# Adjacency rows of the last two tiles and a feed-forward weight issued without waiting for gathers

## The chip, the cores and the metric

The kernel runs on 8 cores of one Trainium2 chip. Every core computes 512 of the 4096 output rows by itself; nothing is exchanged between cores. The metric is device time in microseconds of the slowest core.

## The reference

One layer of a graph attention network with 8 heads of 32, then a feed-forward block. The adjacency matrix holds about two ones in each row of 4096.

```python
mask = adj.astype(float32) + eye(n)                     # adj: 4096 x 4096 int32, sparse
q, k, v = (h @ Wq.T + bq), (h @ Wk.T + bk), (h @ Wv.T + bv)   # h: 4096 x 256, 8 heads of 32
scores = einsum('nhd,mhd->hnm', q, k) / sqrt(32)
scores = where(mask == 0, -1e9, scores)
ctx = einsum('hnm,mhd->nhd', softmax(scores), v).reshape(n, 256)
h1 = layer_norm(h + ctx @ Wo.T + bo, ln1_g, ln1_b)
ff = relu(h1 @ W1.T + b1) @ W2.T + b2                   # W1: 1024 x 256
out = layer_norm(h1 + ff, ln2_g, ln2_b)
```

## The kernel before

A core takes its 512 rows in T = 4 tiles of 128. For a tile, VectorE searches the 4096 columns of adjacency for ones, in two halves of 2048 (`find`, L685; a half is 128 rows of 8 KB, 1,024 KB in all); ScalarE sums the squares of each half as a count for checking (`square`, L507). From the positions found, `keys`, `prefix` (L930), `pairs`, `list` (L936) and `index` (L733) make a list of at most NB x 128 = 384 pairs of row and neighbour, in NB = 3 blocks of 128. GpSimd then gathers the neighbours' rows of x, 1 KB each, one indirect DMA for each block (`gather`, L454; entries past the end of the list move nothing). TensorE turns the gathered rows (`turn`, L959), projects them to keys and values (`kv`, L973) and spreads the queries to the pairs (`qx`, L952). The score of a pair is a product on GpSimd (`prod`, L429) and a sum on VectorE (`sum`, L743); on the way GpSimd also makes the low parts of split numbers (`x_lo`, L421; `q_lo`, L415). Scores are placed back by row (`score`, `back`), the softmax is made, and the context (`ctx`), the output projection (`wo`), the norm and the feed-forward block (`ff1`, L1039, with w1; `ff2`, with w2) follow. If a row has too many ones a dense second path would run; with these inputs it does not.

The order of steps on every engine is written out by hand in four lists at the top (L34 to L66), and each engine takes its steps strictly in that order, waiting on semaphores. On TensorE, for the part that matters here:

```
... qkv:2 spread_T:0 qx:0.0 turn:0.0 turn:0.1 qx:0.1 qx:0.2 prefix:1 kv:0.0 list:1 turn:0.2
qkv:3 kv:0.1 turn:1.0 kv:0.2 qx:1.0 kv:1.0 qx:1.1 back:0 turn:1.1 ... turn:1.2 ...
```

`turn:1.0` is block 0 of tile 1. On GpSimd: `... prod:0.0 gather:1.0 gather:1.1 x_lo:0.2 gather:1.2 prod:0.1 x_lo:1.0 q_lo:1 prod:0.2 ...`, and on VectorE: `... find:2.0 sum:0.1 find:2.1 sum:0.2 score:0 ...`.

Nearly all loads are issued by SyncE (SP), in the order of its program: wqkv, xT, the adjacency rows of tiles 0 and 1, wo, the core's rows of x, the tail rows (norm and bias rows broadcast to all partitions), then the rows of tiles 2 and 3, w1, w2, and at the end the stores. All of them are in one queue (q1 in the profile). The gathers use another queue (q0, software), two small loads of ScalarE a third (q10: the 256 KB of query and key biases, then 10 KB of columns). All queues use the same 16 DMA engines. The adjacency buffer has room for all four tiles. w2 is put over the first half of tile 1, so it waits until three halves have been searched and summed. The profile calls w1 `w`, and the buffer for gathered rows `work`.

Of the kernel before, what the change touches and what calls it, by code (L numbers as in the profile page):

```python
# [18 lines left out]
NB = 3  # L19
# [49 lines left out]
def build(nc, x, xT, xT_all, x_own, adj, wqkvT, woT, w1T, w2T, qk_rows, tail_rows, cols, out):  # L69
    N, D = x.shape  # L70
    ROWS = x_own.shape[0]
    T = ROWS // P
# [15 lines left out]
    with ctx:  # L88
# [3 lines left out]
        def sem(name):  # L92
            return ctx.enter_context(nc.semaphore(name))
# [153 lines left out]
        gathered = [[sem(f"gathered{t}_{k}") for k in range(NB)] for t in range(T)]  # L247
# [62 lines left out]
        @block.sync  # L310
        def _(sp):
            sp.dma_start(wqkv[:, :, :], wqkvT).then_inc(wqkv_in, 16)
            sp.dma_start(xTs[:, :, :], xT).then_inc(xT_in, 16)
            def load_rows(t):
                for b in range(2):
                    i = 2 * t + b
                    sp.dma_start(adjb[:, i * UW:i * UW + HALF], adj[t * P:(t + 1) * P, b * HALF:(b + 1) * HALF]).then_inc(adj_in[i], 16)

            load_rows(0)
            load_rows(1)  # L320
            sp.dma_start(wo[:, :, :], woT).then_inc(wo_in, 16)
            sp.dma_start(xr[:, :, :], x_own.rearrange("(t p) d -> p t d", p=P)).then_inc(xr_in, 16)
            sp.dma_start(tail_b[:, :], tail_rows.partition_broadcast(P)).then_inc(tail_in, 16)
            for t in range(2, T):
                sp.wait_ge(gathered[t - 2][NB - 1], 16)
                load_rows(t)
            sp.wait_ge(gathered[T - 2][NB - 1], 16)
            sp.dma_start(w1[:, :, :], w1T).then_inc(w1_in, 16)
            sp.wait_ge(found, 3)
            sp.wait_ge(squared, 3)  # L330
            sp.dma_start(w2, w2T).then_inc(w2_in, 16)

            def store(v):
                sp.wait_ge(out_ready, v + 1)
                t = v % T
                sp.dma_start(out[t * P:(t + 1) * P, :], ob[v % 2][:, :]).then_inc(out_stored[v % 2], 16)

            for v in range(T):
                store(v)
            for i in range(2):  # L340
                sp.wait_ge(out_stored[i], 16 * T // 2)
            sp.wait_ge(flag_ready, 1)
            nf = sp.value_load(flag[0:1, 0:1], min_val=0, max_val=1)
            with sp.If(nf > 0):
                sp.dma_start(wqkv[:, :, :], wqkvT).then_inc(wqkv_in, 16)
                for c in range(NCH):
                    if c > 0:
                        sp.wait_ge(f_kv, c)
                    sp.dma_start(fxT, xT_all[:, :, c * CH:(c + 1) * CH]).then_inc(f_x, 16)
                for t in range(T):  # L350
                    if t > 0:
                        sp.wait_ge(f_mask_free, t)
                    sp.dma_start(fadj, adj[t * P:(t + 1) * P, :]).then_inc(f_adj, 16)
                    store(T + t)
                for i in range(2):
                    sp.wait_ge(out_stored[i], 16 * T)

        @block.gpsimd
        def _(pool):
# [103 lines left out]
            def bias_b2(_):  # L463

                pool.wait_ge(tail_in, 16)
                st.mark(nc.gpsimd.tensor_tensor(b2_b, b2_b, n1_b, ALU.add))
                st.wait()
# [26 lines left out]
        def _(act):  # L494
# [20 lines left out]
            def wkv_hi_(_):  # L515
                act.wait_ge(wqkv_in, 16)
                nc.scalar.copy(wkv_hi[:, :, :], wqkv[:, :, D:3 * D]).then_inc(wkv_hi_ready, 1)
# [135 lines left out]
        def _(dve):  # L653
# [189 lines left out]
            def flags(_):  # L843

                st.mark(nc.vector.tensor_tensor(over[:, :], off[:, :], cnt[:, :], ALU.add))
                st.mark(nc.vector.tensor_scalar(found_hits[:, :], raw[:, :, :].rearrange("p t s -> p (t s)"), float(HALF), None, ALU.is_lt))
                st.wait()
                st.mark(nc.vector.tensor_reduce(hits[:, :], found_hits[:, :].rearrange("p (i s) -> p i s", s=FOUND), AX, ALU.add))
                st.wait()
                dve.wait_ge(squared, 2 * T)  # L850
                nc.vector.tensor_tensor(bad[:, 0:2 * T], sq[:, :], hits[:, :], ALU.not_equal).then_inc(bad_ready, 1)
                nc.vector.tensor_scalar(bad[:, 2 * T:3 * T], over[:, :], float(PAIRS), None, ALU.is_gt).then_inc(bad_ready, 1)
# [312 lines left out]
```

## Time and profile before

| | us |
|---|---|
| median of three timed runs | 141.35 |
| the three runs | 139.91 to 141.56 |
| spans of the 8 cores in the profiled execution | 134.0 to 137.1 |
| longest span (core 2) | 137.1 |
| median of the cores of die 0, of die 1 | 136.8, 136.0 |
| DVE, PE busy (core 1, the one of the printed page) | 87.0, 96.2 |
| bytes moved by the DMA engines of that core | 15.37 MB |

The span of a core runs from its first to its last instruction; the time contains what lies around it too. For the profiled execution itself only the spans are known. Busy times say little here, as the engines wait for each other by turns; what is read is when a step started, and what ended the idle time before it (in brackets at the end of a row).

### The profile page before, as it was taken

Reading aid. Unit: us, or ns where it says so; the run is one execution under the profiler, and the core shown is the slowest. Engines: PE = TensorE matmul, PEld = TensorE weight load, DVE = VectorE, ACT = ScalarE, POOL = GpSimd, SP = SyncE. Lnnn points to the kernel's source line nnn. Section 1 sums busy time; section 2 is a strip of 40 time slices with the busy share of each in tenths; the row PEclk is TensorE's granted clock in tenths of the full one; section 3 lists DMA queues with packets and bytes.
Section 4 is the critical chain, followed back from the end, with each engine's and each line's share of the span. In section 5 each row is a group of like instructions: output and inputs, shape, how many; then the busy total and the mean of one; then the engine's idle time right before and its main releaser. Section 6 shows DMA issues by size and latency. Waiting matters only on the chain.

```text
span 136.8 us, 1786 instructions; the slowest of 8 cores (134.0 to 137.1 us)
## 1 busy us (share of the span) xinstructions
PE 96.2 (70%) x498; PEld 75.0 (55%) x498; DVE 87.0 (64%) x222; ACT 73.6 (54%) x180; POOL 72.6 (53%) x95
## 2 busy tenths in 40 slices
PE   0008781794996648798797795699979899795900
PEld 0004340454764436576676784457969698694800
DVE  1000799798993998959998869993694526004460
ACT  3000797006396845776491995542756947749410
POOL 7200098087659956558556589870352720389520
PEclk9999998568699998569999999856999999999985
DMA  4989999723983595002893020000000000001111
GB/s 91 226 266 362 326 334 285 260 52 66 357 225 76 132 323 168 0 19 59 232 247 134 5 66 3 0 0 0 0 5 0 2 0 0 5 0 38 38 43 50
DMA packets 3998, 15.37 MB, mean 112 GB/s; under 512 B 787, under 2 KB 1811, under 8 KB 2704
## 3 DMA queue, kind: packets, MB, share of 16 engines
q1 hardware_dynamic: 3120, 13.89, 33.6%
q0 software_dynamic: 576, 1.04, 2.9%
q10 hardware_dynamic: 288, 0.27, 0.8%
q8 instruction: 6, 0.10, 0.3%
q14 instruction: 8, 0.07, 0.2%
HBM read 15.21 MB, written 0.52 MB: 115 GB/s over the span
## 4 chain that ended last, share of the span: by engine, by line
DVE 34%; PE 32%; DMA 11%; issue 10%; POOL 5%; ACT 4%; SPq 1%; DVEq 0%; POOLq 0%; ACTq 0%
DMA adjb<-in_adj 11%; PE ps L1005 8%; PE ps L1039 7%; DVE raw L685 7%; PE ps L1051 7%; PE ps L973 4%; POOL work L454 4%; DVE less L767 3%; PE ps L936 2%; DVE work L790 2%; DVE scr L748 2%; DVE spread L720 2%; PE ps L952 2%; DVE placed L752 2%; DVE hitv L694 1%
## 5 line engine op out<-in xcount | busy, mean ns | idle before, releaser
L922 PE MATMUL ps<-wqkv,xTs 128*128 128x512 f32 (+1 forms) x32 | 16.1, 664 | 11.8 <-DMA xTs<-in_xT 10.8
L507 ACT ACTIVATE work<-adjb 128x2048 uint8<-128x2048 int32 x8 | 15.4, 1921 | 10.5 <-DMA adjb<-in_adj 10.4
L685 DVE FIND_INDEX8 raw<-ones,adjb 128x8 uint32<-128x2056 int32 x8 | 18.3, 2293 | 0.0
L922 PEld LDWEIGHTS ps<-wqkv,xTs 128*128 128x128 f32 x32 | 7.9, 259 | 19.0 <-issue 16.8
L454 POOL DMA_INDIRECT work<-in_x,idx x12 | 12.4, 1030 | 10.2 <-DVE idx L733 8.2
L1039 PE MATMUL ps<-h1T,w 128*128 128x128 f32 x128 | 16.0, 278 | 0.8 <-ACT h1T L581 0.8
L1039 PEld LDWEIGHTS ps<-h1T,w 128*128 128x128 f32 x128 | 14.9, 192 | 1.1 <-ACT h1T L581 1.1
L396 POOL TENSOR_TENSOR hid_lo<-xTs,hid_hi 128x512 fp32r<-128x512 f32 x6 | 7.6, 1274 | 9.8 <-ACT hid_hi L594 9.8
L973 PE MATMUL ps<-wkv_hi,xgT_hi 128*128 128x512 f32 x24 | 9.3, 473 | 3.0 <-issue 2.7
L560 ACT COPY work<-ps 128x512 f32<-128x512 f32 x12 | 6.9, 587 | 7.7 <-PE ps L973 7.6
L1051 PE MATMUL ps<-w_hi,hid_hi 128*128 128x256 f32 x32 | 9.5, 298 | 1.8 <-DVE wqkv L826 1.8
L590 ACT ACTIVATE xTs<-ps,col 128x128 f32<-128x128 f32 x32 | 9.1, 372 | 2.3 <-PE ps L1051 2.0
L402 POOL TENSOR_TENSOR QB<-QB,work 128x256 f32<-128x256 f32 x4 | 2.9, 732 | 13.1 <-ACT Vs L528 13.1
L1005 PE MATMUL ps<-work,rows_of 128*128 128x264 f32 x24 | 9.3, 535 | 0.2
L421 POOL TENSOR_TENSOR xgT_lo<-work,xgT_hi 128x256 fp32r<-128x256 f32 x9 | 6.7, 749 | 5.2 <-ACT work L554 5.1
L429 POOL TENSOR_TENSOR work<-work 128x256 f32<-128x256 f32 x9 | 6.9, 767 | 4.7 <-ACT work L560 4.2
L685 DVE MATCH_VALUE_LOAD raw<-ones,adjb 128x8 f32 x8 | 0.7, 85 | 13.3 <-DMA adjb<-in_adj 13.3
L1051 PE MATMUL ps<-w_hi,hid_lo 128*128 128x256 f32 x32 | 9.0, 281 | 0.0
L1051 PE MATMUL ps<-w_lo,hid_hi 128*128 128x256 f32 x32 | 9.0, 281 | 0.0
L389 POOL TENSOR_TENSOR w_lo<-adjb,w_hi 128x512 fp32r<-128x512 f32 x4 | 5.3, 1316 | 6.7 <-ACT w_hi L522 6.7
L973 PE MATMUL ps<-wkv_lo,xgT_hi 128*128 128x512 f32 x24 | 8.5, 442 | 0.0
L973 PE MATMUL ps<-wkv_hi,xgT_lo 128*128 128x512 f32 x24 | 7.9, 414 | 0.0
(134 smaller groups left out, 252.8 us busy)
## 6 DMA issues: line engine op xcount, KB each, us to landing
adjb<-in_adj SPq DMA_DIRECT2D x8, 1024.0 KB, 10.3
w<-in_w1T SPq DMA_DIRECT2D x1, 1024.0 KB, 6.4
adjb<-in_w2T SPq DMA_DIRECT2D x1, 1024.0 KB, 9.3
wqkv<-in_wqkvT SPq DMA_DIRECT2D x1, 768.0 KB, 7.6
tail_b<-in_tail_rows SPq DMA_DIRECT2D x1, 768.0 KB, 19.9
xTs<-in_xT SPq DMA_DIRECT2D x1, 512.0 KB, 9.4
xr<-in_x_own SPq DMA_DIRECT2D x1, 512.0 KB, 18.6
out_rows<-ob SPq DMA_DIRECT2D x4, 128.0 KB, 1.9
```

The costliest lines, as they stand in the source:

```text
L396: nc.gpsimd.tensor_tensor(hid_lo[:, c, :], hid[:, c, :], hid_hi[:, c, :].bitcast(F32), ALU.subtract).then_inc(hid_lo_ready[0], 1)
L429: nc.gpsimd.tensor_tensor(prod[:, k, :], kvs[:, t % 2, k, 0:D], qe[:, t % 2, k, 0:D], ALU.mult).then_inc(prod_ready, 1)
L454: pool.indirect_dma_start(out=xg[:, t % 2, k, :], out_offset=None, in_=x[:, :], in_offset=bass.IndirectOffsetOnAxis(ap=idx[:, t, k:k + 1], ...
L507: nc.scalar.activation(junk, adjb[:, i * UW:i * UW + HALF], ACT.Square, accum_out=sq[:, i:i + 1]).then_inc(squared, 1)
L560: nc.scalar.copy(kvs[:, t % 2, k, :], src).then_inc(ring_read, 1)
L590: ins = nc.scalar.activation(hid[:, u * U + c, :], src[:, c * P:(c + 1) * P], ACT.Relu, bias=b1_c[:, u * U + c:u * U + c + 1])
L685: nc.vector.max_index(raw[:, t, b * FOUND:(b + 1) * FOUND], ones8[:, :], adjb[:, i * UW:(i + 1) * UW]).then_inc(found, 1)
L922: ins = nc.tensor.matmul(dst, xTs[:, k, t * P:(t + 1) * P], wqkv[:, k, c0:c1], start=(k == 0), stop=(k == KD - 1))
L973: ins = nc.tensor.matmul(dst, a[:, i % 2, c, :], w[:, c, :], start=(n == 0), stop=(n == len(parts) - 1))
L1005: ins = nc.tensor.matmul(ctx_p[:, 0:QBW], ident[:, :] if k == NB else rows_of[:, t % 2, k, :].bitcast(F32), weighed_v[:, t % 2, k, :], sta ...
L1039: ins = nc.tensor.matmul(dst[:, i * P:(i + 1) * P], w1[:, k, c * P:(c + 1) * P], h1T[:, k, :], start=(k == 0), stop=(k == KD - 1))
L1051: ins = nc.tensor.matmul(ff2_p[:, 0:D], h[:, c, :], w[:, c, :], start=(c == 0 and n == 0), stop=(c == KF - 1 and n == 2))
```

## The change

SP no longer waits for gathers. Before, it issued the adjacency rows of tile 2 after the last gather of tile 0 had landed, those of tile 3 after the last gather of tile 1, and w1 after the last gather of tile 2 (T - 2). After the change these five DMAs follow the tail rows at once. The two waits ahead of w2 stay, as does the order of all DMAs.

```diff
             sp.dma_start(tail_b[:, :], tail_rows.partition_broadcast(P)).then_inc(tail_in, 16)
             for t in range(2, T):
-                sp.wait_ge(gathered[t - 2][NB - 1], 16)
                 load_rows(t)
-            sp.wait_ge(gathered[T - 2][NB - 1], 16)
             sp.dma_start(w1[:, :, :], w1T).then_inc(w1_in, 16)
             sp.wait_ge(found, 3)
             sp.wait_ge(squared, 3)
             sp.dma_start(w2, w2T).then_inc(w2_in, 16)
```

## Rows read from the trace of the kernel before

**Rows 1.** Cores: span and mean granted TensorE clock.
```profile
core 2: 137.1 us, clock 0.900
```
**Rows 2.** Waits of core 2: us in total, times, longest.
```profile
DVE raw L685 <- DMA adjb<-in_adj: 14.4, 2, 13.7
```
**Rows 3.** Timeline of VectorE on core 2 (start, us, operation), last row core 0.
```profile
18.05 0.09 DVE L685 MATCH_VALUE_LOAD raw<-ones,adjb 128x8 f32 x1 [0.71 <-DMA adjb<-in_adj]
...
27.83 2.29 DVE L685 FIND_INDEX8 raw<-ones,adjb 128x8 uint32<-128x2056 int32 x1
...
35.69 0.49 DVE L716 TENSOR_SCALAR work<-work,ps,cnt 128x384 f32<-128x384 f32 x1 [0.44 <-PE ps L930]
...
48.80 0.40 DVE L743 TENSOR_REDUCE sums<-work 128x8 f32<-128x256 f32 x1
...
40.33 0.09 DVE L685 MATCH_VALUE_LOAD raw<-ones,adjb 128x8 f32 x1 [0.52 <-DMA adjb<-in_adj]
```
**Rows 4.** Timeline of TensorE on core 2, last row core 1.
```profile
33.93 0.60 PE L959 MATMUL ps<-ident,work 128*128 128x128 f32 x4
...
44.42 0.38 PE L959 MATMUL ps<-ident,work 128*128 128x128 f32 x2
...
74.49 2.03 PE L1039 MATMUL ps<-h1T,w 128*128 128x128 f32 x16
...
43.03 0.44 PE L959 MATMUL ps<-ident,work 128*128 128x128 f32 x2 [1.05 <-DMA work<-in_x,idx]
```
**Rows 5.** Timeline of GpSimd on core 2.
```profile
28.20 1.18 POOL L454 DMA_INDIRECT work<-in_x,idx  x1 [4.00 <-DVE idx L733]
29.68 1.00 POOL L454 DMA_INDIRECT work<-in_x,idx  x1 [0.30 <-issue]
...
41.10 1.04 POOL L454 DMA_INDIRECT work<-in_x,idx  x1 [0.82 <-DVE idx L733]
...
46.10 0.73 POOL L421 TENSOR_TENSOR xgT_lo<-work,xgT_hi 128x256 fp32r<-128x256 f32 x1
...
47.48 0.73 POOL L429 TENSOR_TENSOR work<-work 128x256 f32<-128x256 f32 x1
```
**Rows 6.** Timeline of SP's DMA issues on core 2.
```profile
8.39 0.97 SPq L323 DMA_DIRECT2D tail_b<-in_tail_rows  x1
33.87 15.02 SPq L317 DMA_DIRECT2D adjb<-in_adj  x4
```
**Rows 7.** DMA queues and issues of core 2 (KB each, us to landing).
```profile
q0 software_dynamic: 576, 1.13, 3.0%
...
tail_b<-in_tail_rows SPq DMA_DIRECT2D x1, 768.0 KB, 20.6
...
work<-in_qk_rows ACTq DMA_DIRECT2D x1, 256.0 KB, 8.5
...
col<-in_cols ACTq DMA_DIRECT2D x1, 10.0 KB, 10.9
```
**Rows 8.** DMA queues of core 2 from 12 to 20 us, then 2 to 7.
```profile
DMA packets 372, 2.72 MB, mean 340 GB/s; under 512 B 40, under 2 KB 40, under 8 KB 40
...
q1 hardware_dynamic: 372, 2.72, 100.2%
...
q1 hardware_dynamic: 108, 0.66, 71.2%
q10 hardware_dynamic: 98, 0.20, 18.4%
```
**Rows 9.** Gathers issued at 28.20 and 29.68 (core 2), 39.42 (core 0).
```profile
work<-in_x,idx POOLq DMA_INDIRECT x1, 3.1
...
work<-in_x,idx POOLq DMA_INDIRECT x1, 2.8
...
work<-in_x,idx POOLq DMA_INDIRECT x1, 4.0
```
**Rows 10.** Timeline of ScalarE on core 2.
```profile
45.36 0.39 ACT L554 COPY work<-ps 128x256 f32<-128x256 f32 x1
```

## The prediction

> **What bounds the kernel now.** I read the cores first: core 2 has the longest span, 137.1 us [rows 1], against a median of 141.35 us over three timed runs, so some 4.25 us lie outside the span; all sums below are made on core 2's span and the 4.25 us are carried along. Next came the waits on DMA, since the change moves only loads. DVE waited for adjacency rows twice, 14.4 us in all with one wait of 13.7 us, the start of the kernel [rows 2]. That leaves 0.7 us for the other wait, and it is the second half of tile 0 at 18.05 us, which the change does not touch [rows 3]: on this core no find on tiles 2 and 3 waits for its rows. Core 0 alone waits there, 0.52 us [rows 3]. The first feed-forward matmul has no wait ahead of it either [rows 4]. So nothing that sets the end waits for the loads that the change issues earlier: the time that they spend behind a wait on SP is free. What the loads share is the 16 DMA engines, and there the gathers are on the path: POOL issues tile 0's first two gathers at 28.20 and 29.68 us, tile 1's first at 41.10 us [rows 5], and PE's transposes of them stand in TensorE's one fixed order, ahead of prefix 1, whose result DVE already waits 0.44 us for [rows 3, 4].
>
> **What the change moves.** It removes three waits from SP and adds no instruction. SP finishes its first group with the tail rows, begun at 8.39 us and 0.97 us long; it issued tile 2's rows only at 33.87 us, when the last gather of tile 0 had landed [rows 6]. Now the four halves of tiles 2 and 3, then w1, follow at once, at about 1 us each as the last issue shows, so by some 15 us. Behind them the w2 load still waits for the third find and the third square; tile 1's first find begins near 28 us and takes 2.29 us [rows 3], so w2 is queued near 30 us, before w1 is through, and no gap opens in front of it. Its target, tile 1's first half, is free by then because the wait stays.
>
> On the queue these are six transfers of 1,024 KB, 6.29 MB, behind the tail rows, which land at 8.39 + 20.6 = 29.0 us [rows 6, 7]. In a stretch in which the engines are full, a core moves 340 GB/s [rows 8], so the burst takes 6.29 / 0.340 = 18.5 us and ends near 47.5 us. Loads ahead of it in the same queue keep their place; I charge them nothing. Before, gathers of tile 0 had the DMA engines to themselves and tile 1's met the end of tile 2's rows. Now both sets run wholly inside the burst, and those of tiles 2 and 3 stay outside it.
>
> **Cost of a gather in the burst.** A full stretch shows 372 packets of the SP queue, 40 of them small, at 100.2% of 16 engines over 8 us: 1.002 x 128 / 332 = 0.386 us for one 8 KB row [rows 8]. The gathers made 576 packets in 12 gathers [rows 7], 48 each, 3 on each engine. How two queues share an engine is seen at the start: between 2 and 7 us the ScalarE queue passed 98 packets while SP's passed 108 [rows 8], nearly one for one. The 10 KB of columns, issued right behind the 256 KB of biases on that queue, needed 10.9 us to land where those took 8.5 us [rows 7]: at least 2.4 us for 9 packets on each engine (8 rows and the completion), 0.27 us each, which is less than one large packet of the other queue. So a gather pays three turns, 3 x 0.386 = 1.2 us more. The bounds: nothing, if its packets fit into idle moments, and 2.4 us, if two rows pass per turn. The nearest direct row is core 0's first gather of tile 1, which met the end of tile 2's rows and took 4.0 us, where gathers without company took 3.1 and 2.8 [rows 9], so 0.9 to 1.2 us for a part of its flight. I take 1.2 us.
>
> The Trainium skill (DMA: Bandwidth & Descriptors, Queues, rings and completion order) says that an engine takes turns between queues packet by packet. The one-for-one count above agrees. It also calls 9 to 17 descriptors typical of one packet; where a load's packets were that long, the sum would be that of the last rival below, and the same count speaks against it.
>
> **Where 1.2 us goes.** Tile 0: the first gather lands at 28.20 + 3.1 = 31.3 us, now 32.5; the second lay at 29.68 + 2.8 = 32.5 us, and now comes behind the first in its ring: one gather's own service there is 1.2 us and some 0.5 us for two 4 KB packets (the half of an 8 KB row's 0.386 us each, and the completion), 1.7 us, so 34.2 us. PE's four transposes start at 33.93 us [rows 4], the second gather's pair after half of their 0.60 us, so needed at about 34.2: cost 0, and 0 to 2.2 us over the bounds. The third gather lands later still, but its transposes stand after kv 0.0 and prefix 1, with over 3 us to spare by the same count.
>
> Tile 1: the first gather is issued at 41.10 us and has the same 2.8 us row, so 43.9 us; its transposes start at 44.42 us, slack 0.5 us. On core 1 the slack is gone: PE waited 1.05 us there [rows 4]. Then it passes ACT's copies, done at 45.74 us [rows 10], before POOL's x_lo at 46.10 us (slack 0.36), POOL's product for pair block 2, done at 48.20 us, and DVE's sum at 48.80 us, which stands behind a find in any case (slack 0.6) [rows 3, 5]. Together 1.4 us on core 2 and about 1.0 us on cores without the first slack. So 1.2 us is nearly swallowed: 0 to 0.2 us left, 1.0 us at the upper bound. The second gather's transposes stand behind back 0 in PE's order, which needs that same sum, so they have microseconds to spare.
>
> On the other side core 0 gets its 0.52 us for find 2.0 back, but it is the shortest core. Skews between the 16 engines, of which the slowest counts, are not in the rows; I put 0.2 us on it as an estimate from the 0.3 us by which the direct row's 0.9 to 1.2 us spreads. Sum: 0 + 0.2 + 0.2 = +0.4 us, so 137.5 us of span and 141.35 + 0.4 = 141.7 us.
>
> **Rivals.** *Slower: two rows per turn.* A gather then pays 2.4 us. Tile 0's second gather lands at 31.3 + 2.4 + 2.9 = 36.6 us, PE's order holds prefix 1 back by 2.4 us, and the tile 1 gather adds 1.0 us: +3.4 us, 144.8 us. It decides as soon as the second gather lands after 34.2 us. For it: the second gather has no slack left in my sum. Against it: the count of 108 to 98. The Trainium skill (same page, Latency and other measured facts) gives HBM access 0.2 us on average and 2 us at high load; an added 1.8 us per landing would have about this size by another road, and core 0's row bears out half of it at most.
>
> *Much slower: a load's eight rows on an engine go in one turn.* Three turns are 3 x 8 x 0.386 = 9.3 us a gather; the second gather would land near 50 us, when the burst is over, PE would stall some 14 us, and the time would be 155 us. Both rows at the start speak against it.
>
> *Faster: the burst hardly touches gathers, and the early rows help.* Tile 2's rows then land by 29.0 + 2 x 3.1 = 35.2 us instead of beside tile 1's gathers; the cores that wait for that gather gain up to 1.05 us [rows 4], 140.3 us. This needs gathers to pass tile 3's rows free of charge; the columns' row speaks against it.
>
> *The waits do nothing either way:* SP's later issues are held back because the queue is full. The tail's issue took 0.97 us, so a full queue may already slow SP. The engines would still always have the next rows before them; the time stays as in my forecast, and I count it there.
>
> **How the numbers follow.** Chances: forecast 0.72, two rows per turn 0.13, eight rows 0.02, faster 0.13. A measurement of this kernel tells some 2%, 2.8 us, from no change. The faster rival ends inside that (I leave 0.03 for more than its price), the slower one past it: faster 0.03, same 0.83, slower 0.14. The range runs from the lowest of the runs before, 139.9 us, which also takes in the faster rival, to 144.6 us, short of the middle of the slower one.
>
> **What would show it.** In the profile after: the GB/s row full to about 47 us and near zero until the stores; SP's issues done by some 20 us; tile 0's first gathers landing 4.0 to 4.5 us after issue in place of 3.1 and 2.8; no new wait of PE for the gathers of tile 0 above 0.5 us; PE's wait ahead of tile 1's first transposes up by about 1 us, and DVE's sum at 48.80 us moved by under 0.5 us. A wait of over 1 us for the second gather of tile 0 would prove the turn count wrong. A span below 135 us would mean that a wait I call free was not.

## The result, and the profile after

| | before | after |
|---|---|---|
| median of four runs, us | 140.87 | 149.39 |
| the four runs | 139.91 to 141.56 | 148.90 to 149.92 |
| longest span in the profiled execution | 137.1 (core 2) | 145.6 (core 1) |
| core 2, on which the prediction was worked out | 137.1 | 144.3 |

The change makes the kernel slower: ratio 1.059, 95% interval 1.053 to 1.066. The prediction was 141.7 us with a range up to 144.6 us. The added 8.5 us are all in the spans. In some executions cores run longer at a lower granted clock; ratios and intervals leave these out, the medians named contain them. Core 2 is read here, since its rows of before stand above. First its span, then its waits (us in total, times, longest); they answer to [rows 1, 2].

```profile
core 2: 144.3 us, clock 0.910
```
```profile
DVE raw L683 <- DMA adjb<-in_adj: 12.9, 1, 12.9
...
PE ps L957 <- DMA work<-in_x,idx: 8.3, 4, 3.7
...
DVE work L714 <- PE ps L928: 4.5, 1, 4.5
```

Line numbers are 2 lower than before. No find waits for rows except at the start, as before. New is the second line: TensorE waits 8.3 us for gathered rows, where it waited 0.4 us. The timeline of GpSimd (start, duration) and the landing of the same three gathers, tile 0's first two and tile 1's first, in the order of the rows (the number behind the comma is us from issue to landing), answer to [rows 5, 9]:

```profile
27.53 1.18 POOL L452 DMA_INDIRECT work<-in_x,idx  x1 [4.01 <-DVE idx L731]
29.02 1.00 POOL L452 DMA_INDIRECT work<-in_x,idx  x1 [0.30 <-issue]
...
44.38 1.03 POOL L452 DMA_INDIRECT work<-in_x,idx  x1 [0.82 <-DVE idx L731]
```
```profile
work<-in_x,idx POOLq DMA_INDIRECT x1, 8.7
...
work<-in_x,idx POOLq DMA_INDIRECT x1, 8.5
...
work<-in_x,idx POOLq DMA_INDIRECT x1, 6.5
```

Before, these took 3.1, 2.8 and 2.8 us. Over the eight cores tile 0's first two gathers now land 7.7 to 10.1 us after issue. What that does is seen on TensorE ([rows 4] of before) and on VectorE ([rows 3]); the bracket is the idle time just before and what ended it:

```profile
36.30 0.69 PE L957 MATMUL ps<-ident,work 128*128 128x128 f32 x2 [3.18 <-DMA work<-in_x,idx]
37.59 0.69 PE L957 MATMUL ps<-ident,work 128*128 128x128 f32 x2 [0.60 <-DMA work<-in_x,idx]
...
38.95 0.42 PE L928 MATMUL ps<-cnt,work 128*128 128x1 f32 x2
...
50.95 0.69 PE L957 MATMUL ps<-ident,work 128*128 128x128 f32 x2 [3.69 <-DMA work<-in_x,idx]
...
82.55 2.03 PE L1037 MATMUL ps<-h1T,w 128*128 128x128 f32 x16
```
```profile
39.41 0.66 DVE L714 TENSOR_SCALAR work<-work,ps,cnt 128x384 f32<-128x384 f32 x1 [4.45 <-PE ps L928]
...
55.66 0.42 DVE L741 TENSOR_REDUCE sums<-work 128x8 f32<-128x256 f32 x1 [3.51 <-POOL work L427]
```

The chain, against the rows of before: TensorE waits for tile 0's first two gathers, 3.18 + 0.60 us. Prefix 1 stands behind them in its fixed order, so VectorE gets it late and waits 4.45 us, where it waited 0.44; its step starts at 39.41 in place of 35.69 us, 3.72 us later. Tile 1's first gather is issued at 44.38 in place of 41.10 us, 3.28 us later. It too meets the burst and needs 3.7 us more; TensorE idles 3.69 us for it, and the transposes start at 50.95 in place of 44.42 us, 6.53 us later. The sum at 48.80 us is now at 55.66 us, 6.86 us later. From there the distance changes little: 8.06 us at the first feed-forward matmul, which waits for no weight, and 7.2 us at the end.

Between those transposes and that sum stands one more cost, in `kv:0.2`, which TensorE does right behind the transposes. Its stretch in the kernel before and then in the changed one (start and end, length, TensorE's busy time with the number of matmuls that touch the stretch, granted clock, share of the DMA engines, GB/s):

```profile
44.55:46.17 1.62, 1.62 (x9) 1.00 0.09 28
...
51.29:54.20 2.91, 2.91 (x9) 0.50 0.00 0
```

The step takes 1.29 us longer, at a granted clock of 0.50 (the lower of the two levels, 1.2 and 2.4 GHz) in place of 1.00; ahead of it TensorE had sat idle for those 3.69 us. The product for the sum needs its result.

The burst itself, in the GB/s row of core 2 (40 slices of the span, 3.6 us each), and SP's issues, for [rows 6]:

```profile
GB/s 120 208 256 370 343 332 248 317 328 301 302 311 328 179 6 5 5 0 0 70 0 0 0 5 36 45 0 0 0 0 5 0 2 0 0 5 36 36 41 45
```
```profile
7.30 12.69 SPq L317 DMA_DIRECT2D adjb<-in_adj  x4
20.03 0.50 SPq L326 DMA_DIRECT2D w<-in_w1T  x1
29.48 0.33 SPq L329 DMA_DIRECT2D adjb<-in_w2T  x1
```

Last, how the gathers pass the burst. Two stretches of core 2: from the issue of the first gather to 32.5 us, and from there until it has landed (packets of each queue, MB, share of 16 engines); q0 are the gathers.

```profile
q1 hardware_dynamic: 225, 1.61, 97.5%
...
q1 hardware_dynamic: 114, 0.85, 68.3%
q0 software_dynamic: 96, 0.27, 31.6%
```

Before, the first packets of q0 ran 1.9 us after the issue: none from 28.20 to 30.05 us, and then, up to 31.30 us, all 48 of one gather:

```profile
q0 software_dynamic: 48, 0.13, 37.4%
```

Now 5.0 us pass without one, while 225 packets of SP's queue do. Only then do the two queues take turns, 96 packets to 114. What SP has issued and what has not landed yet is called the stock below.

### The profile page after: what moved, and what is told of

Same layout as the page of the kernel before. It is cut to its first block, busy times and chain, and to the rows that moved or that the text cites. A ratio compares the mean times of both kernels' runs of the same rounds, so it can differ in the third digit from the quotient of the medians.

```text
span 145.2 us, 1786 instructions; the slowest of 8 cores (141.5 to 145.6 us)
## 1 busy us (share of the span) xinstructions
PE 98.4 (68%) x498; PEld 77.1 (53%) x498; DVE 87.2 (60%) x222; ACT 73.9 (51%) x180; POOL 73.2 (50%) x95
## 4 chain that ended last, share of the span: by engine, by line
PE 31%; DVE 28%; DMA 21%; issue 8%; ACT 4%; POOL 4%; SPq 1%; DVEq 0%; POOLq 0%; ACTq 0%
DMA adjb<-in_adj 11%; DMA work<-in_x,idx 11%; PE ps L1037 7%; PE ps L1049 6%; PE ps L1003 6%; PE ps L971 5%; DVE raw L683 3%; DVE work L788 3%; DVE less L765 3%; DVE hitv L692 2%; PE ps L950 2%; DVE spread L718 1%; DVE val L690 1%; PE ps L957 1%; DVE st L803 1%
## 5 line engine op out<-in xcount | busy, mean ns | idle before, releaser
L452 POOL DMA_INDIRECT work<-in_x,idx x12 | 12.4, 1029 | 10.1 <-DVE idx L731 7.8
L971 PE MATMUL ps<-wkv_hi,xgT_hi 128*128 128x512 f32 x24 | 10.6, 530 | 2.5 <-issue 2.3
L957 PE MATMUL ps<-ident,work 128*128 128x128 f32 x24 | 5.9, 334 | 8.8 <-DMA work<-in_x,idx 8.8
L551 ACT CAST xgT_hi<-ps 128x256 fp32r<-128x256 f32 x12 | 4.5, 375 | 11.5 <-PE ps L957 11.4
L971 PE MATMUL ps<-wkv_lo,xgT_hi 128*128 128x512 f32 x24 | 9.2, 471 | 0.0
L971 PE MATMUL ps<-wkv_hi,xgT_lo 128*128 128x512 f32 x24 | 9.0, 464 | 0.0
```

Of the source, the lines that this page charges most:

```text
L452: pool.indirect_dma_start(out=xg[:, t % 2, k, :], out_offset=None, in_=x[:, :], in_offset=bass.IndirectOffsetOnAxis(ap=idx[:, t, k:k + 1], ...
L957: ins = nc.tensor.transpose(dst[:, c * P:(c + 1) * P], xg[:, t % 2, k, c * P:(c + 1) * P], ident[:, :])
L971: ins = nc.tensor.matmul(dst, a[:, i % 2, c, :], w[:, c, :], start=(n == 0), stop=(n == len(parts) - 1))
```

## The experiments

All use the same inputs and the same arithmetic; ratios are to the kernel before, run on the same chip, with 95% intervals.

**Parts of the change.** Only the wait ahead of tile 2's rows is removed (the edit is shown against the changed kernel):

```diff
             for t in range(2, T):
+                if t > 2:
+                    sp.wait_ge(gathered[t - 2][NB - 1], 16)
                 load_rows(t)
+            sp.wait_ge(gathered[T - 2][NB - 1], 16)
```

> Only the rows of tile 2 are issued early; the waits ahead of tile 3's rows and w1 stay. Theory A (tile 0's gathers wait behind 8 KB rows on the same DMA engines, and TensorE's fixed order passes that on): 2 MB end near 35.5 us, so the first gather of tile 0 lands 7 to 9 us after issue, PE waits about 3 to 4 us for it and less for the second; tile 1's gathers land as before; time 144 to 146.5 us. Theory B (the loss comes mainly from tile 1's gathers or later): 141 to 142.5 us.

Measured: 143.64 us, ratio 1.017 (1.005 to 1.028). On core 2, the landing of tile 0's first gather and TensorE's waits:

```profile
work<-in_x,idx POOLq DMA_INDIRECT x1, 7.0
```
```profile
36.19 0.69 PE L960 MATMUL ps<-ident,work 128*128 128x128 f32 x2 [1.24 <-DMA work<-in_x,idx]
37.48 0.69 PE L960 MATMUL ps<-ident,work 128*128 128x128 f32 x2 [0.60 <-DMA work<-in_x,idx]
```

So 2 MB ahead of the gathers give 6.8 to 7.8 us for the first gather of every core. Tile 1's first two take the 2.7 to 2.8 us of before again, wherever the profile shows their landing. The price is smaller than I expected: TensorE waits 1.2 to 2.8 us for the first gather on the eight cores, not 3 to 4, and the time lies between the ranges of the two theories.

The other part: tile 2's wait stays, those of tile 3 and w1 go (`if t == 2:` ahead of the wait, and none ahead of w1).

> The wait ahead of tile 2's rows stays, those ahead of tile 3's rows and w1 go, so 6 MB run from about 34 to 52 us, over tile 1's gathers only. Theory A: tile 0's gathers land in about 3 us as before; tile 1's first gather meets a deep queue and lands 7 to 9 us after issue, PE waits 4 to 6 us at its transposes, of which about 1 us is swallowed; time 144 to 147 us. If only tile 0's gathers suffer (because PE holds back prefix 1 there): 141 to 143 us.

Measured: 147.17 us, ratio 1.043 (1.032 to 1.054). Tile 0's gathers take 3.0 and 2.8 us, as in theory A; now tile 1's first one meets the burst, which SP now issues between 32 and 38 us. Core 2, its landing, and TensorE's wait for it:

```profile
work<-in_x,idx POOLq DMA_INDIRECT x1, 9.6
```
```profile
49.55 0.69 PE L959 MATMUL ps<-ident,work 128*128 128x128 f32 x2 [7.11 <-DMA work<-in_x,idx]
```

By their ratios the two parts add 2.4 and 6.1 us (0.0166 and 0.0429 of 141.84), and the whole change 8.3 us (0.0592 of 140.87). The sums agree within the intervals, which are some 1.6 us wide each way for a part. The pieces differ: on core 2 the changed kernel loses 3.72 us up to the prefix step and TensorE idles 3.69 us for tile 1's gather, which comes late and meets the end of the burst; alone, the one part makes TensorE wait 1.24 + 0.60 us and the other 7.11. Of the second part, w1 alone (only the wait ahead of w1 is removed):

> Only the wait ahead of w1 goes, so w1 and w2 follow tile 3's rows from about 48 to 61 us, when no gather is in flight but perhaps tile 2's at 60 us. Both theories: 140 to 142.5 us, no change.

Measured: 140.92 us, ratio 0.997 (0.992 to 1.002). Tile 2's first gather lands 3.8 and 4.6 us after issue on two cores, and no loss is seen. So the price belongs to the adjacency rows that stand before gathers with little slack.

**Is it the order on the engines?** The changed kernel, with prefix 1 and list 1 put ahead of tile 0's transposes on TensorE, and tile 1's first two gathers ahead of tile 0's low parts on GpSimd:

```diff
-qx:0.0 turn:0.0 turn:0.1 qx:0.1 qx:0.2 prefix:1 kv:0.0 list:1 turn:0.2
+qx:0.0 prefix:1 turn:0.0 list:1 turn:0.1 qx:0.1 qx:0.2 kv:0.0 turn:0.2
```
```diff
-qadd:2 x_lo:0.0 q_bk:1 x_lo:0.1 prod:0.0 gather:1.0 gather:1.1 x_lo:0.2 gather:1.2
+qadd:2 q_bk:1 gather:1.0 gather:1.1 x_lo:0.0 x_lo:0.1 prod:0.0 x_lo:0.2 gather:1.2
```

> All rows early as in the changed kernel, but TensorE does prefix 1 and list 1 ahead of the transposes of tile 0's first and second gather, and GpSimd issues tile 1's first two gathers ahead of the steps that need tile 0's. If most of the loss is that PE's fixed order holds back work that needs no gather: prefix 1 at about 35 us in place of 41, 145 to 147 us. If tile 0's own data are what everything waits for: 148.5 to 150 us.

Measured: 148.65 us, ratio 1.053 (1.044 to 1.062), not to be told from the changed kernel's. On core 2 prefix 1 is no longer held up (VectorE's step starts at 36.17 us without a wait) and tile 1's first gather is issued at 40.11 us in place of 44.38. But it lands 7.9 us later, and VectorE waits for the product of tile 0 instead:

```profile
47.68 0.42 DVE L741 TENSOR_REDUCE sums<-work 128x8 f32<-128x256 f32 x1 [7.51 <-POOL work L427]
```

The gathered rows themselves are needed; the order decides only where the wait shows.

**Is it counted in packets of the other queue?** The changed kernel, with each row of tiles 2 and 3 sent in four DMAs of 2 KB a row (abridged):

```diff
-sp.dma_start(adjb[:, i * UW:i * UW + HALF], adj[..., b * HALF:(b + 1) * HALF])
+for c in range(4):   # w = HALF // 4
+    sp.dma_start(adjb[:, i * UW + c * w:i * UW + (c + 1) * w], adj[..., b * HALF + c * w:b * HALF + (c + 1) * w])
```

> All rows early as in the changed kernel, the same bytes, but rows of tiles 2 and 3 in four pieces of 2 KB, each a DMA of its own. If a gather's packet waits for packets of the other queue by number (one or two a turn): a turn costs a quarter, the first gather lands 4 to 5.5 us after issue, time 142 to 145 us. If it waits for bytes already under way, or for a busy HBM: 8 to 9 us again, 148 to 150 us.

Measured: 149.10 us, ratio 1.057 (1.045 to 1.068). The first gather of core 2 took 8.6 us, 8.7 with 8 KB rows. From its issue to its landing SP's queue passed

```profile
q1 hardware_dynamic: 1113, 2.12, 88.1%
```

With 8 KB rows it had been 339 packets and 2.46 MB (225 + 114, 1.61 + 0.85): near the same bytes, in three times the packets. A gather that pays for a number of turns would have paid a quarter of their bytes. So no fixed number of packets per turn explains it.

**Is it HBM?** Cores with even numbers keep the waits, the others drop them (a flag that SP reads from memory decides):

> Cores 0, 2, 4, 6 keep the three waits, cores 1, 3, 5, 7 drop them (SP reads one word of input and branches; one 4-byte load more at the start). If gathers wait for rows on their own core's DMA engines: 3.0 and 2.8 us landings and no wait for tile 0 on even cores, 7.5 to 9 us on odd ones. If it is the chip's memory that is busy: landings of 5 us and more on even cores too, and shorter ones than 8 us on odd cores.

Measured: 144.13 us, median of two runs. First gather of core 0 (waits kept), then of core 1 (dropped):

```profile
work<-in_x,idx POOLq DMA_INDIRECT x1, 3.8
...
work<-in_x,idx POOLq DMA_INDIRECT x1, 6.6
```

On the four even cores the first two gathers of tile 0 take 3.3 to 4.0 us, on the odd ones 6.2 to 6.8. So a burst of the neighbours adds up to 1.2 us to a core that has none itself, and the core's own burst some 3 us beside that. But the odd cores land sooner than the 7.5 us that I expected at least, and sooner than the 7.7 to 10.1 us of the changed kernel, where all eight cores burst; landings under 8 us there were what I had expected if the chip's memory is busy. Core 1, SP's queue from the issue of the first gather to its landing, 6.6 us here and 9.0 us in the changed kernel:

```profile
q1 hardware_dynamic: 355, 2.55, 92.6%
...
q1 hardware_dynamic: 355, 2.56, 84.2%
```

The same 355 packets pass first. The core's own queue decides how much that is; how long it takes depends on how many cores load at once, and 2.4 us of the 9.0 go with that. The other way round, the kernel before with all waits, and on SP two copies of 1,024 KB from one place of the core's own SBUF to another, which touch no HBM:

```diff
+            sp.wait_ge(adj_in[0], 16)
+            for i in (6, 7):
+                sp.dma_start(adjb[:, i * UW:i * UW + HALF], adjb[:, 0:HALF]).then_inc(copied, 16)
             for t in range(2, T):
+                if t == 3:
+                    sp.wait_ge(copied, 32)
                 sp.wait_ge(gathered[t - 2][NB - 1], 16)
                 load_rows(t)
```

> The kernel before with all its waits, and two copies of 1,024 KB from tile 0's rows in SBUF to tile 3's place in SBUF behind the tail rows, 8 KB a row in SP's queue, no HBM in it (tile 3's rows are loaded over them later). If the DMA engines' queues are the cause: tile 0's gathers land 6 to 8 us after issue as with tile 2's rows early. If HBM is the cause: 3 to 4 us.

Measured: 142.31 us in one run. The first gather of core 2, and below it the stretch from 28 to 34 us, in which the copies run:

```profile
work<-in_x,idx POOLq DMA_INDIRECT x1, 6.4
```
```profile
DMA packets 415, 2.38 MB, mean 396 GB/s; under 512 B 87, under 2 KB 87, under 8 KB 170
```

The same 2 MB from HBM gave 7.0 us. Most of the delay at 2 MB needs no loads from HBM: it is the stock on the core's own DMA engines. The form differs a little: over the cores the first packet of the gather runs 1.9 to 3.5 us after the issue here, 4.0 to 5.0 us with tile 2's rows early, and the landings shown are 5.9 to 6.7 and 6.8 to 7.8 us. With one run, the time itself is not read.

**Is it the depth of the stock?** The changed kernel, but SP waits for each half (1,024 KB) to land before it issues the next one (abridged):

```diff
+            sp.wait_ge(tail_in, 16)
             for i in range(4, 8):
                 sp.dma_start(<half i>).then_inc(adj_in[i], 16)
+                sp.wait_ge(adj_in[i], 16)
             sp.dma_start(w1[:, :, :], w1T).then_inc(w1_in, 16)
```

> The changed kernel, but SP waits for the tail rows to land and then for each half (1,024 KB) before it issues the next one, and w1 after the last. No wait for a gather, the same bytes, and a transfer under way nearly all the time from 29 to about 55 us; what differs is that never more than 1,024 KB (64 KB on each DMA engine) are queued. Theory: what a gather pays is the stock of large packets that its engines already hold, so it falls with the depth of the queue: at most 1,024 KB / 340 GB/s = 3.1 us more than without company, so landings of 3 to 6 us in place of 9 to 10, PE's waits for tile 0 under 1 us each, 141 to 144.5 us. Rival: a gather only shares the engines packet by packet with whatever is under way, however much stands behind it; then it lands 7 to 10 us after issue as in the changed kernel, PE waits 3 us or more, and the time is 147 to 150 us.

Measured: 145.99 us (144.06 to 149.02), ratio 1.036 (1.024 to 1.047). The clearest case is core 3. Its first two gathers are issued at 28.68 and 30.13 us. The last packets of the tail rows end at 29.0 us, and then none runs until 31.0. SP issues the half at 29.34 us; it lands at 35.4. From 30.6 to 33.6 us, and then from 33.6 to 35.9, the queues moved:

```profile
q1 hardware_dynamic: 104, 0.85, 85.8%
...
q0 software_dynamic: 144, 0.23, 27.3%
q1 hardware_dynamic: 40, 0.20, 21.0%
```

All 144 packets of three gathers run only as the half drains, although the first had been issued ahead of it and, at 1.9 us from issue to first packet, would have begun at 30.6 us, before the half's first packet. From issue to landing it takes:

```profile
work<-in_x,idx POOLq DMA_INDIRECT x1, 6.9
```

The landings are nearer to the depth theory than to the rival: of tile 0's first two gathers on the eight cores 13 of 16 lie within its 3 to 6 us and three above, up to 7.3. A gather waits for the landing of a half, here 6.1 us after its issue, not for 1,024 KB at 340 GB/s. TensorE's waits are 1.7 to 4.3 us in all. The time fits neither: I had put it at 144.5 us at most, and only the shortest run is below that. The burst now lasts until w1 is through, and its halves meet tile 1's gathers as well, which land 3.3 to 6.5 us after issue.

Smaller still: pieces of 256 KB, two at most under way (the waits alternate between two semaphores for each half).

> The changed kernel, but the halves of tiles 2 and 3 are cut into pieces of 256 KB (2 KB of each row) and SP issues a piece only when the last but one has landed, the first when the tail rows have; w1 behind them whole. Never more than 512 KB (32 KB on each engine) are queued. By the theory of the queue's depth a gather pays at most 512 KB / 340 GB/s = 1.5 us: it lands 3 to 4.6 us after issue, PE waits for tile 0 under 0.5 us, and the time is 140 to 143 us, near the kernel before. By the rival (sharing alone counts, not depth) landings stay at 6 us and more and the time is 146 us or more. A wait of VectorE for rows would be another thing: 16 pieces at 2 per 3 us end near 29 + 24 = 53 us, and the halves of tile 2 are searched from 41 us, so up to 1 us there is possible.

Measured: 144.12 us, ratio 1.021 (1.012 to 1.031). On core 2 tile 0's first gather takes 3.4 us, its second 4.9, tile 1's first 4.5; w1, whole and behind the last piece at 56.14 us, meets tile 2's first gather:

```profile
work<-in_x,idx POOLq DMA_INDIRECT x1, 3.4
...
work<-in_x,idx POOLq DMA_INDIRECT x1, 4.9
...
work<-in_x,idx POOLq DMA_INDIRECT x1, 4.5
...
work<-in_x,idx POOLq DMA_INDIRECT x1, 7.2
```

So the landing falls with the stock, on core 2 from 8.7 us at several MB to 3.4 and 4.9 at 512 KB. Over the cores it is 3.0 to 6.1 us for tile 0's first two, so the 4.6 us that I expected at most is passed here too. The time stays above that of before, which I had expected to be all but reached: what is spread thinner lies in the way of more gathers, and w1, which was not cut, makes TensorE wait up to 3.9 us for tile 2's first. What 512 KB pieces alone cost is therefore not shown.

**A way to be faster?** VectorE is idle for 2.4 us ahead of a sum in both kernels, waiting for GpSimd's product, which stands behind a gather's issue. The kernel before, with `prod:0.1` ahead of `gather:1.2` on GpSimd:

> The kernel before with its waits; on GpSimd the product of tile 0's block 1 goes ahead of the issue of tile 1's third gather, which takes 1.0 us and delivers data only for transposes 5 us later. DVE sat idle 2.4 us for that product before its second find on tile 2. If that chain sets the end: 0.7 to 1.1 us less than before. If another chain takes over: no change.

Measured: 141.96 us, ratio 1.014 (1.009 to 1.019), so no gain and if anything a small loss. On core 2 the product waits for ScalarE's copy instead, and so gains nothing (45.41 us before), while the third gather moves behind it and pushes the next product from 47.48 us [rows 5] to 48.92:

```profile
45.56 0.74 POOL L429 TENSOR_TENSOR work<-work 128x256 f32<-128x256 f32 x1 [1.26 <-ACT work L560]
46.45 1.04 POOL L454 DMA_INDIRECT work<-in_x,idx  x1
48.92 0.72 POOL L429 TENSOR_TENSOR work<-work 128x256 f32<-128x256 f32 x1
```

No version here beats the kernel before.

## Why the prediction was wrong

- *Nothing that sets the end waits for the loads*: right. The early rows won no time, and w1 alone was free.
- *SP's issues done by some 20 us*: right, at 20.5 us, though not at 1 us each, which would have given the 15 us of its working: four took 12.69 us.
- *The burst from 29.0 to 47.5 us*: about 4 us short. The GB/s row is full through its 13th slice, that is to 47 us, and half full in the next; the last of the six loads, w2, issued at 29.48 us, lands at 51.4.
- *A gather in the burst pays three turns, 1.2 us, at most 2.4*: wrong, and this is the step that failed. On core 2 it pays 8.7 - 3.1 = 5.6 us. Of these, 3.1 us pass before its first packet (5.0 in place of 1.9 us), for which the sum had no term. The other 2.5 us are the turns, and there the count one for one was fair (96 to 114), but the size was that of the upper bound; the 96 packets are those of two gathers, which were taking turns by then.
- *The rows it was taken from* showed something else. The first microseconds [rows 8] show two queues once both are being served, not how long a newcomer waits to be served. Core 0's gather [rows 9] met the end of tile 2's rows, 0.78 MB in 112 packets from its issue to its landing; its 0.9 to 1.2 us is the price of a small stock.
- *Tile 0's second gather costs nothing, tile 1's is nearly swallowed*: wrong because of that step. The slack of tile 0 was counted well: the second gather landed at 37.5 us, 3.3 us after it was needed, and the prefix step came 3.72 us late. At tile 1 the 0.5 us ahead of the transposes was used up. The 0.96 us behind them (0.36 and 0.6) brought nothing, as `kv:0.2` at the lower granted clock took 1.29 us more, and the sum had no term for that: the transposes come 6.53 us late, the sum 6.86.
- *Rivals*: two rows per turn named the right place and the right wait, with 144.8 us; its mechanism, a number of packets per turn, is excluded by the 2 KB rows, and eight rows per turn by the same run.

What the runs put in place of the step: a gather issued into a standing stock of large transfers does not land until much of that stock is through. With 1 to 2 MB it lands about when they do; with 6 MB about 2.5 MB pass between its issue and its landing (1.61 + 0.85 on core 2, 2.56 on core 1). Shown is the dependence on the stock, that packet size hardly matters, and that a burst without HBM delays a gather nearly as much. Loads of the other cores change how fast the stock passes (6.6 or 9.0 us for the same 355 packets). Open is what holds the gather (its descriptors, or reads already under way), and what ends the wait at some 2.5 MB. Its first packet is not always late: tile 1's first gather, with w1 and w2 under way, began 1.95 us after its issue and still landed at 6.5.

The Trainium skill (DMA: Bandwidth & Descriptors, Queues, rings and completion order) has an engine take turns between the queues it has work for. The stretch from 32.5 us agrees, 96 packets to 114. The one ahead of it, 225 to none with a gather issued, does not fit a gather that takes its turns from its issue on, and there the measurement decides. Either the gather was not yet work for the engines in these 5 us, or the turns were not taken; no run tells which.

## What to carry to other kernels

A load that nobody waits for is not free to issue early: before a wait on the issuing queue is taken away, look at which small transfers on the critical path are issued while the larger ones stand, and charge each of them the time until the stock has landed (here 5 to 7 us for 1 MB just issued; of a larger stock some 2.5 MB, 7.7 to 10.1 us from issue to landing), not a turn per packet. Cutting the load into pieces lowers the price of one meeting and raises the number of meetings. Putting it into a gap behind the last gather, as the waits of before do, was best here: TensorE waited 0.4 to 1.5 us for gathers on a core, 6.6 to 8.8 us in the changed kernel.

The Trainium skill (DMA: Bandwidth & Descriptors, Rules for kernel authors) advises to issue a DMA early and wait on its semaphore late; here that cost 5.9%, because the early DMAs stood ahead of later, shorter ones.

## What the runs showed of the hardware that was not expected

- A gather issued 0.66 us ahead of a 1,024 KB load on the other queue was served behind 104 of that load's 144 packets, although the engines ran no packet from 29.0 to 31.0 us (core 3, one half at a time: 28.68 against 29.34 us, landing 6.9 us after issue).
- The landing is near the same for rows of 2 KB and of 8 KB (8.6 and 8.7 us).
- Copies inside SBUF hold gathers up nearly as loads from HBM do (6.4 against 7.0 us with 2 MB).
- The same 355 packets of SP's queue passed ahead of core 1's gather in 6.6 us with four cores bursting and in 9.0 us with eight.
- SP can be held up while it issues: four loads took 12.69 us to issue behind the loads of the start, where the one before them took 0.94 us. With tile 2's wait kept they find the queue empty, and all six go out in 3.2 us on core 2 (33.20 to 36.38 us).
